# A decoder layer in one program: the expert stage's loops written out on four engines

## The chip, the cores and the metric

One core of a Trainium2 chip runs the whole program. The metric is the device time of one execution in microseconds. The core's engines are TensorE (PE, with its weight loads shown as PEld), VectorE (DVE), ScalarE (ACT), GpSimd (POOL) and SyncE (SP); each runs its own stream of instructions, and they meet through semaphores.

## The reference, cut to what matters

The layer takes 32 batches of 128 tokens with 512 features and does three steps, each with a layer norm ahead of it and a residual behind it: a differential attention, a cross attention, and a mixture of experts. The change concerns the last one:

```python
logits = jnp.where(old_to_new[None, :] == -1, -jnp.inf, x @ gate_weight.T)
top_v, top_i = jax.lax.top_k(softmax(logits), 8)
...
xb = jnp.zeros((E, CAP + 1, H)).at[flat_e, pos_c].set(x[tok])   # E = 48 experts, CAP = 192 slots
gu = jnp.einsum('ech,eoh->eco', xb[:, :CAP], gate_up_proj)      # 512 -> 2 x 192
g, u = jnp.split(gu, 2, axis=-1)
out = jnp.einsum('eci,ehi->ech', silu(g) * u, down_proj)        # 192 -> 512
final = jnp.zeros_like(x).at[tok].add(y * w[:, None])
```

## The kernel before

The program has two stages. The **batch stage** works through 32 batches (attention, cross attention, routing), six of them in flight at once, and scatters normalised token rows into a table in HBM, 192 slots for each of 48 experts. The **expert stage** then works through the 48 experts. For an expert, SP loads its gate and up weights (`gu_sb`, L437), its 192 rows in two parts (`rows`, a piece of `arena`, L455 and L457) and the first part of its down weights (`dn_sb`, L443). Every product is formed from a high and a low part of each operand: ACT copies the rounded high part, DVE subtracts to get the low part, and PE sums high by high, high by low and low by high.

The expert stage is staggered in turns. In one turn PE does three things, in this order: 36 matmuls of 128x192 for the gate and up product of one expert ("up", L1403), 8 transposes of the rows of the next expert ("turn", L1419), and 10 matmuls of 128x512 for the down product of the expert before ("down", L1437). DVE and ACT do the splits and activations that go with each. POOL adds the results into the output in HBM with two indirect DMAs per expert (L690); before the adds of an expert it waits until both adds of the expert before it have landed. POOL's instructions of this stage are written out already.

Two turns make a trip (even and odd expert, with buffers to match). On PE, ACT and DVE the function `expert_turns` writes out the first three trips (pairs 0 to 2), loops over pairs 3 to 23 with `Fori` (21 trips, 42 turns), and writes out two more. In the loop the pair number stands in a register: wait values and addresses that depend on it are made by register instructions, and each trip ends with a compare and branch (L400). SP has a loop of its own over pairs 1 to 22 (L551), in which it waits for DVE to finish the low part of an expert's gate and up weights (`split_done`), and then issues the load of the weights of two experts on, both row loads of the next expert, and the down weights. The batch stage has a loop of the same kind in `turns` (L385).

Of the kernel before, what the change touches and what calls it, by code (L numbers as in the profile page):

```python
# [27 lines left out]
E = 48  # L28
# [58 lines left out]
def decoder_layer(nc, x, ctx_rows, ctx_t, mask, weights, lambdas, subln, gate, gate_up, down_proj,  # L87
# [9 lines left out]
    with stack:  # L97
# [291 lines left out]


        ESKEW = {"gather": 0, "turn": 1, "up": 2, "down": 3}
        EPAIRS, EFIRST, ELAST = (E + 4) // 2, 3, E // 2

        def expert_turns(eng, turn):
            def trip(pair):
                for j in range(2):
                    turn({k: Batch(pair, j - s, E) for k, s in ESKEW.items()})
            for pair in range(EFIRST):
                trip(pair)
            with eng.Fori(EFIRST, ELAST) as pair:  # L400
                trip(pair)
            for pair in range(ELAST, EPAIRS):
                trip(pair)

        LOW_PIECES, HIGH_PIECES = 4, 2
# [10 lines left out]
        def _(sp):  # L416
# [17 lines left out]
            def load_gate_up(e):  # L434
                if e.back(2).exists():
                    sp.wait_ge(wgu_v.sem, wgu_v.after(e.back(2), "low"))
                sp.dma_start(gu_sb[:, e.parity, :, :], gate_up[bass.ds(e.index * P, P), :, :])\  # L437
                  .then_inc(d_gu[e.parity], 16)

            def load_down(e):  # L440
                if e.back(2).exists():
                    sp.wait_ge(wdn_v.sem, wdn_v.after(e.back(2), "low"))
                sp.dma_start(dn_sb[:, e.parity, :], down_proj[bass.ds(e.index * P, P), :])\  # L443
                  .then_inc(d_dn[e.parity], 16)
# [99 lines left out]
            def split_done(k):  # L544

                sp.wait_ge(wgu_v.sem, wgu_v.after(k, "low"))
# [1 line left out]
            load_gate_up(Batch(1, 0, E))  # L548
            load_gate_up(Batch(1, 1, E))
            load_rows(Batch(1, 0, E))  # L550
            with sp.Fori(1, E // 2 - 1) as pair:  # L551
                for off in range(2):
                    k = Batch(pair, off, E)
                    split_done(k)
                    load_gate_up(k.next().next())
                    load_rows(k.next())
                    load_down(k)
# [150 lines left out]
        def _(act):  # L708
# [107 lines left out]
            def expert_turn(b):  # L816
# [30 lines left out]
                if u.exists():  # L847
# [5 lines left out]
                    copy(dn_high[:, u.parity, 0, :], dn_sb[:, u.parity, :], wdn_a)  # L853
                    copy(dn2_high(u), dn2_raw(u), wdn_a)
            expert_turns(act, expert_turn)

        @block.vector
# [637 lines left out]
```

## Time and profile before

| what | value |
|---|---|
| median of 3 runs | 1058.58 us (1058.12 to 1059.19) |
| profiled execution, its own time | 1056.41 us |
| its span, first to last instruction | 1054.5 us |
| mean granted TensorE clock | 0.989 |
| PE busy over the span | 1014.9 us, 96% |
| DVE, ACT, POOL busy | 832.8, 625.0, 556.1 us |
| turns of the expert stage inside the PE loop | 42, from 715.24 to 1023.10 us |

The profile is one execution. The busy time of PE is that of matmuls whose ends are modelled, so a busy PE is not one at its peak. Times of rows are microseconds from the start of the span. The profile does not count register, branch and semaphore instructions as busy; where they are shown, it is under a queue's name (PEldq, ACTq, DVEq, SPq).

### The profile page before, as it was taken

How to read it: one execution, taken by the hardware profiler on the slowest of the kernel's cores; microseconds unless marked ns; L12 is line 12 of the kernel's file. 1: busy time of each engine (PE TensorE's matmuls, PEld its weight loads, DVE VectorE, ACT ScalarE, POOL GpSimd, SP SyncE). 2: the span in 40 equal slices, each digit the busy share in tenths (PEclk: the TensorE clock that was granted, in tenths of full speed). 3: DMA queues.
4: the chain of work that ended last, by engine and by line, in shares of the span. 5: the costliest groups of instructions: out<-in, count | busy, mean ns of one | idle time of the engine just before them, and what ended most of it. 6: DMA issues, size and time to landing. Idle time of an engine off the chain costs nothing.

```text
span 1054.5 us, 24037 instructions
## 1 busy us (share of the span) xinstructions
PE 1014.9 (96%) x6564; PEld 833.4 (79%) x6564; DVE 832.8 (79%) x2255; ACT 625.0 (59%) x1751; POOL 556.1 (53%) x565
## 2 busy tenths in 40 slices
PE   5999999999999999999999997899999999999994
PEld 3787878877877877877878875688888888888883
DVE  5678878878878878878878875478888888888883
ACT  4555555455455455455455453177787777877772
POOL 3225377765665665665666666724343443434434
PEclk9999999999999999999999999899999999999997
DMA  7999675643412211212212514169999999999994
GB/s 291 370 309 242 215 279 208 236 151 124 149 57 63 88 50 61 88 50 62 87 50 63 198 42 170 44 204 259 245 265 252 256 257 248 264 248 260 259 216 68
DMA packets 90652, 185.84 MB, mean 176 GB/s; under 512 B 23944, under 2 KB 24072, under 8 KB 89713
## 3 DMA queue, kind: packets, MB, share of 16 engines
q1 hardware_dynamic: 59232, 145.13, 43.3%
q0 software_dynamic: 31376, 40.20, 16.8%
q8 instruction: 20, 0.33, 0.1%
q14 instruction: 24, 0.19, 0.1%
HBM read 116.04 MB, written 122.00 MB: 226 GB/s over the span
## 4 chain that ended last, share of the span: by engine, by line
PE 71%; issue 8%; POOL 8%; DMA 5%; DVE 5%; ACT 2%; POOLq 0%; SPq 0%; DVEq 0%; ACTq 0%
PE ps L1247 24%; PE ps L1403 15%; PE ps L1437 9%; PE ps L1232 8%; POOL slot_records L597 4%; PE ps L1237 4%; DMA layer_out<-qk_both,slot_table 3%; PE ps L1419 3%; PE ps L1274 2%; PE ps L1345 2%; PE ps L1378 2%; POOL rstd L612 1%; DVE qk_both L1069 1%; POOL layer_out L690 1%; DMA gu_sb<-in_weights 1%
## 5 line engine op out<-in xcount | busy, mean ns | idle before, releaser
L597 POOL DMA_INDIRECT slot_records<-row,slot_idx x240 | 244.4, 1018 | 84.6 <-issue 53.5
L690 POOL DMA_INDIRECT layer_out<-qk_both,slot_table x96 | 144.9, 1510 | 217.7 <-DMA layer_out<-qk_both,slot_table 190.2
L612 POOL TENSOR_TENSOR rstd<-mv,neg_half 128x1 f32<-128x1 f32 x96 | 62.8, 654 | 111.7 <-DVE mv L987 72.7
L1247 PE MATMUL ps<-w_high,xn_high 128*128 128x512 f32 x384 | 113.3, 417 | 0.7 <-ACT xn_high L711 0.7
L746 ACT ACTIVATE arena<-ps,neg_max 128x128 f32<-128x128 f32 x256 | 90.1, 378 | 31.3 <-DVE neg_max L979 31.3
L1247 PE MATMUL ps<-w_low,xn_high 128*128 128x512 f32 x384 | 107.2, 401 | 0.0
L1247 PE MATMUL ps<-w_high,xn_low 128*128 128x512 f32 x384 | 106.9, 400 | 0.0
L711 ACT ACTIVATE xn_t<-ps 128x512 f32<-128x512 f32 x64 | 38.3, 599 | 107.3 <-PE ps L1232 107.2
L1403 PE MATMUL ps<-w_high,w_low 128*128 128x192 f32 x576 | 87.8, 274 | 0.0
L1403 PE MATMUL ps<-w_low,w_high 128*128 128x192 f32 x576 | 87.7, 274 | 0.0
L1403 PE MATMUL ps<-w_high 128*128 128x192 f32 x576 | 86.8, 272 | 0.4 <-DVE w_low L1154 0.4
L1154 DVE TENSOR_TENSOR w_low<-gu_sb,w_high 128x1536 fp32r<-128x1536 f32 x48 | 84.5, 1760 | 2.9 <-ACT w_high L711 1.4
L1403 PEld LDWEIGHTS ps<-w_high 128*128 128x128 f32 x576 | 79.2, 191 | 7.5 <-issue 1.0
L1437 PE MATMUL ps<-w_high 128*128 128x512 f32 x192 | 80.7, 421 | 2.2 <-DVE w_high L1154 2.1
L1247 PEld LDWEIGHTS ps<-w_low,xn_high 128*128 128x128 f32 x384 | 70.4, 190 | 14.0
L1247 PEld LDWEIGHTS ps<-w_high,xn_low 128*128 128x128 f32 x384 | 70.3, 190 | 13.7
L657 POOL TENSOR_TENSOR arena<-qk_both 128x256 f32<-128x256 f32 x64 | 46.4, 745 | 61.4 <-DVE qk_both L1069 61.4
L1232 PEld LDWEIGHTS ps<-ident,arena 128*128 128x128 f32 x392 | 43.4, 142 | 43.2 <-ACT arena L711 13.9
L1403 PEld LDWEIGHTS ps<-w_low,w_high 128*128 128x128 f32 x576 | 75.9, 192 | 0.0
L1403 PEld LDWEIGHTS ps<-w_high,w_low 128*128 128x128 f32 x576 | 75.9, 192 | 0.0
L1437 PE MATMUL ps<-w_high,w_low 128*128 128x512 f32 x192 | 75.9, 395 | 0.0
L1232 PE MATMUL ps<-ident,arena 128*128 128x128 f32 x392 | 62.2, 283 | 13.5 <-ACT arena L758 8.9
(164 smaller groups left out, 2477.1 us busy)
## 6 DMA issues: line engine op xcount, KB each, us to landing
gu_sb<-in_gate_up SPq DMA_DIRECT2D x48, 768.0 KB, 5.3
slot_records<-arena SPq DMA_DIRECT2D x6, 3366.0 KB, 21.6
arena<-slot_records SPq DMA_DIRECT2D x48, 280.5 KB, 4.9
dn_sb<-in_down_proj SPq DMA_DIRECT2D x48, 256.0 KB, 5.5
arena<-in_x SPq DMA_DIRECT2D x32, 256.0 KB, 2.8
x_res<-in_x SPq DMA_DIRECT2D x32, 256.0 KB, 2.9
ctx_t_sb<-in_ctx_t SPq DMA_DIRECT2D x32, 256.0 KB, 3.6
ctx_sb<-in_ctx_rows SPq DMA_DIRECT2D x32, 256.0 KB, 4.1
```

What stands on the lines that cost most here:

```text
L597: pool.indirect_dma_start(out=records, out_offset=bass.IndirectOffsetOnAxis(ap=slot_idx_of(s)[:, k:k + 1], axis=0), in_=row_of(s), in_offs ...
L612: pool.tensor_tensor(rstd[:, :], mv[:, 1:2], neg_half[:, 0:1], ALU.pow).then_inc(steps.sem, 1)
L657: pool.tensor_tensor(qk_rot[:, g, 1, :], qk_cos[:, g, 1, :], qk_sin[:, g, 0, :], ALU.add).then_inc(rope_p.sem, 1)
L690: pool.indirect_dma_start(out=out, out_offset=bass.IndirectOffsetOnAxis(ap=slot_table[0:PART[h], 2 * d.index + h:2 * d.index + h + 1], axi ...
L711: act.activation(dst, src, ACT.Copy).then_inc(steps.sem, 1)
L746: last = act.activation(probs[:, s, h, :], blocks(banks_s[:, s, :])[:, h, :], ACT.Exp, bias=neg_max[:, s, h:h + 1], accum_out=prob_sum[:, ...
L1154: return dve.tensor_tensor(dst, src, high.bitcast(FP32), ALU.subtract)
L1232: last = pe.transpose(blocks(bank)[:, c, :], src(c), ident[:, :])
L1237: last = pe.matmul(dst, left(c), right(c), start=(c == 0), stop=(c == n - 1))
L1247: last = pe.matmul(dst, left[:, c, :], right[:, m, c, :], start=(n == 0 and c == 0), stop=(n == 2 and c == KC - 1))
L1403: last = pe.matmul(dst, left[:, u.parity, k, cols], right[:, u.parity, k, :], start=(n == 0 and k == 0), stop=(n == 2 and k == KC - 1))
L1437: last = pe.matmul(dst, left[0:n, d.parity, 0, part(h)], right[0:n, d.parity, 0, :], start=(i == 0), stop=(i == len(pairs) - 1))
```

## The change

The loop of `expert_turns` goes: all 26 trips are written out on PE, DVE and ACT, with constants in place of registers. SP's loop over pairs 1 to 22 becomes a Python loop, so its instructions are written out too. The order of the instructions on every engine stays, the batch stage keeps its loop, and POOL is not touched.

```diff
-        EPAIRS, EFIRST, ELAST = (E + 4) // 2, 3, E // 2
+        EPAIRS = (E + 4) // 2
 
         def expert_turns(eng, turn):
             def trip(pair):
                 for j in range(2):
                     turn({k: Batch(pair, j - s, E) for k, s in ESKEW.items()})
-            for pair in range(EFIRST):
-                trip(pair)
-            with eng.Fori(EFIRST, ELAST) as pair:
-                trip(pair)
-            for pair in range(ELAST, EPAIRS):
+            for pair in range(EPAIRS):
                 trip(pair)
...
-            with sp.Fori(1, E // 2 - 1) as pair:
+            for pair in range(1, E // 2 - 1):
                 for off in range(2):
```

## Rows read from the trace of the kernel before

**Rows 1.** The page's first part: busy time and share of the span, by engine.
```profile
PE 1014.9 (96%) x6564; PEld 833.4 (79%) x6564; DVE 832.8 (79%) x2255; ACT 625.0 (59%) x1751; POOL 556.1 (53%) x565
```

**Rows 2.** Windows: length, busy (count) by engine, clock, DMA share, GB/s.
```profile
33.00:252.00 219.00, 217.64 (x1345) 175.38 (x1344) 174.06 (x546) 120.90 (x415) 120.42 (x137) 1.00 0.74 244
700.50:707.83 7.33, 7.33 (x56) 6.41 (x55) 6.33 (x13) 5.60 (x12) 3.91 (x2) 1.00 0.88 214
707.83:715.24 7.41, 7.41 (x56) 6.45 (x55) 6.38 (x12) 5.64 (x12) 3.11 (x2) 1.00 0.80 257
715.24:1023.10 307.86, 307.86 (x2270) 268.77 (x2269) 268.06 (x504) 235.31 (x463) 124.37 (x84) 1.00 0.97 255
1023.10:1030.41 7.31, 7.31 (x55) 6.40 (x54) 6.46 (x12) 5.61 (x12) 3.48 (x4) 1.00 0.55 96
```

**Rows 3.** Waits, 715.24 to 1023.10: total us, times, longest.
```profile
POOL layer_out L690 <- DMA layer_out<-qk_both,slot_table: 171.0, 42, 5.9
...
DVE qk_both L1191 <- PE ps L1437: 22.9, 42, 0.6
...
POOL layer_out L690 <- ACT qk_both L713: 4.0, 13, 0.3
```

**Rows 4.** Timeline of POOL at the end of the program.
```profile
1040.82 1.56 POOL L690 DMA_INDIRECT layer_out<-qk_both,slot_table  x1 [2.87 <-DMA layer_out<-qk_both,slot_table]
...
1047.02 1.56 POOL L690 DMA_INDIRECT layer_out<-qk_both,slot_table  x1 [2.91 <-DMA layer_out<-qk_both,slot_table]
```

**Rows 5.** Line 400, the loop's own instructions: ns min/median/max.
```profile
L400 PEldq COMPARE_BRANCH  x21: 76/208/209, 727.6 to 1020.8; - x21
...
L400 DVEq COMPARE_BRANCH  x21: 50/56/62, 732.5 to 1025.7; - x21
```

**Rows 6.** Timeline of DVE in the loop, then behind it: start, us.
```profile
804.65 1.76 DVE L1154 TENSOR_TENSOR w_low<-gu_sb,w_high 128x1536 fp32r<-128x1536 f32 x1
...
807.05 0.69 DVE L1154 TENSOR_TENSOR w_high<-arena,w_high 64x512 fp32r<-64x512 f32 x1
...
1017.28 1.76 DVE L1154 TENSOR_TENSOR w_low<-gu_sb,w_high 128x1536 fp32r<-128x1536 f32 x1
```

**Rows 7.** Timeline of SP's loads, in its loop and then behind it.
```profile
806.65 0.33 SPq L437 DMA_DIRECT2D gu_sb<-in_gate_up  x1
807.31 0.33 SPq L455 DMA_DIRECT2D arena<-slot_records  x1
807.84 0.49 SPq L457 DMA_DIRECT2D arena<-slot_records  x1
...
1019.07 0.34 SPq L455 DMA_DIRECT2D arena<-slot_records  x1
1019.46 0.50 SPq L457 DMA_DIRECT2D arena<-slot_records  x1
```

**Rows 8.** Line 457, the second row load, 715.24 to 1023.10.
```profile
DMA to landing us min/median/max: 3.7/5.7/6.4
```

**Rows 9.** Timeline of PE in the loop: a down product, a turn's transposes.
```profile
808.09 0.50 PE L1437 MATMUL ps<-w_high 128*128 128x512 f32 x1
...
814.50 0.60 PE L1419 MATMUL ps<-ident,arena 128*128 128x128 f32 x4
```

**Rows 10.** DMA queues, 33 to 252: packets, MB, share of 16 engines.
```profile
GB/s 392 375 382 334 395 377 316 207 192 196 311 204 275 303 250 183 54 296 396 313 237 308 108 220 325 118 191 244 306 113 160 322 141 162 120 296 110 73 185 258
...
q8 instruction: 10, 0.16, 0.3%
q14 instruction: 14, 0.11, 0.2%
```

**Rows 11.** DMA queues, 765 to 1020: packets in all, and every queue.
```profile
DMA packets 25680, 65.24 MB, mean 256 GB/s; under 512 B 3347, under 2 KB 3347, under 8 KB 25680
...
q1 hardware_dynamic: 17877, 51.52, 66.1%
q0 software_dynamic: 7803, 13.72, 31.4%
```

**Rows 12.** DMA queues, 700.5 to 723: instruction packets.
```profile
q8 instruction: 2, 0.03, 0.6%
q14 instruction: 2, 0.02, 0.2%
```

## The prediction

> **What bounds the kernel now.** I read the page first: PE is busy for 96% of the span [rows 1]. An average says little about one stage, so I cut the expert stage into windows whose edges are the first up matmul of a turn. The loop's 42 turns take 307.86 us, and PE is busy for all of it, at a granted clock of 1.00 [rows 2]. One turn is 307.86 / 42 = 7.330 us. The reader should see that nothing else is full there: DVE works 268 of the 308 us, ACT 235, POOL 124. The list of waits for the same stretch names POOL, ACT and DVE as waiting, DVE for PE once a turn, and no matmul of PE at all [rows 3]. So inside the loop PE sets the pace, and what loop code costs DVE, ACT or SP is hidden unless it delays PE.
>
> Two things lie close behind PE. POOL waits once per expert for its own adds to land, 171 us in 42 waits [rows 3]. And the DMA engines show a share of 0.97 [rows 2]. Behind the loop the order turns round: POOL's last two experts start 1047.02 − 1040.82 = 6.20 us apart, each after a wait for the adds before it [rows 4], so the last microseconds are POOL's chain of adds.
>
> **What the change takes away on PE.** The trace of before has the price of written-out turns, because the trips at both ends are written out. The turn before the loop that is free of a late load takes 7.33 us, and the first one behind it 7.31 [rows 2]. (The one from 707.83 takes 7.41; it is the last before the loop, with the start-up loads still crowded, and I don't use it as a price.) The loop's turn is 7.330. So the gain is 0.000 to 0.020 us per turn, 0 to 0.84 us in 42; I take the middle, 7.32, and get 42 × 0.010 = **−0.4 us**. That seems small beside a compare and branch of 208 ns on PE's queue, 21 times [rows 5], which would be 4.4 us if PE's array stood still for it. It does not: in the window of 307.86 us no idle time is left [rows 2]. The matmuls queued ahead cover the branch; were that cover gone, its full price of 4.4 us would show, and it would already show in 7.330.
>
> **What it takes away on DVE, ACT and SP.** The register instructions before waits and addresses go. I cost that at nothing, since PE covers these engines: DVE has 307.86 − 268.06 = 39.8 us free in the stretch, ACT 72.6 [rows 2]. What it does move is the loads. In the loop DVE ends the low part of the gate and up weights at 804.65 + 1.76 = 806.41 [rows 6], and SP issues the second row load at 807.84 [rows 7], 1.43 us later. Behind the loop, with constants, the same end is 1017.28 + 1.76 = 1019.04 [rows 6], the next load starts 0.03 us later and its follower 0.39 us after that [rows 7]. With one gate-up load ahead that makes 0.03 + 0.39 + 0.39 = 0.8 us in place of 1.43: rows land about 0.6 us earlier. Their slack is small: issued at 807.84, landed 5.7 us later in the median and 6.4 at most [rows 8], so at 813.54 to 814.24, for transposes that start at 814.50 [rows 9]. Slack 0.26 to 0.96 now, some 0.9 to 1.6 then. It buys no time, as PE does not wait for these rows today, but it matters for the next term. For the end of the program I keep two bounds: POOL's adds could follow the earlier loads, −0.6 us, or not at all, 0. I take 0, since POOL's pace in the loop is held by the adds themselves [rows 3].
>
> **What it adds: instruction packets.** Written-out code must be brought in by DMA. Between 33 and 252 us, where the batch stage is written out, queue q8 moved 10 packets and q14 moved 14 [rows 10]; from 765 to 1020, inside the expert loops, neither appears [rows 11]. PE and PEld executed 1345 + 1344 = 2689 instructions in the former window [rows 2], 269 per packet of q8, and I read q8 as PE's. A turn has 54 + 54 of them (2270 + 2269 over 42), and 40 turns are newly written out: 4320 / 269 = 16 packets. Likewise DVE, ACT and POOL executed 1098 between 33 and 252, 78 per packet of q14; the expert turns have (504 + 463) / 42 = 23 on DVE and ACT, so 40 × 23 / 78 = 12, with SP's perhaps 15. A packet of q8 holds one DMA engine for 0.003 × 16 × 219 / 10 = 1.05 us, one of q14 for 0.50 us [rows 10].
>
> What do they cost? Lower bound, nothing: the turn from 700.50, early in a stretch of 22.5 us with two packets of each queue [rows 12], took 7.33 us like the rest. Upper bound: a packet of 1.05 us lies wholly ahead of the row load on one engine, and rows are as late as they ever are, with 0.26 + 0.6 = 0.86 us of slack; then PE waits 1.05 − 0.86 = 0.19 us, and 16 × 0.19 = 3.0 us. With the median slack of 1.56 us it waits for nothing. I take 0. For the adds the bound is that the DMA engines are really full: 16 × 1.05 + 15 × 0.50 = 24 us of one engine's time, spread over 16 engines, 1.5 us. A share of 0.97 would speak for that, but these engines moved 255 GB/s in the loop [rows 2] and up to 396 in a slice of the written-out batch stage [rows 10], so the share holds packets that wait on each other rather than engines at their limit. I take 0 here too.
>
> **Sum.** The profiled execution has a span of 1054.5 us and a time of 1056.41, 1.9 us around the span, which the change doesn't touch. 1056.41 − 0.4 = 1056.0. The median of the runs, 1058.58, lies 2.2 us above the profiled time, and the prediction is for such a median: 1058.58 − 0.4 = **1058.2 us**. The three runs spread over 1.1 us, so a change below about 0.2%, 2.1 us, can't be told from none.
>
> **Rivals.**
> 1. *The row loads come late (slower).* Each of PE's 16 packets falls on an engine that still has rows to deliver, and the transposes wait. For it: the tight slack [rows 8, 9]. Against it: the loads start earlier, and a packet must meet the slowest engine. It decides once a packet costs PE (2.1 + 0.4) / 16 = 0.16 us. Price: +3.0, less the 0.4, so 1061.2.
> 2. *The adds pay for the packets.* The chain of adds, which sets the end [rows 4], is the bound, and every engine-microsecond counts: +1.5, less the 0.4, so 1059.7; no measurable change. For it: 171 us of waits on adds [rows 3]. Against it: in the loop POOL also waited 13 times for ACT [rows 3], so it is not always behind.
> 3. *Control code holds PE up after all (faster).* DVE's last low part ends at 807.05 + 0.69 = 807.74 [rows 6] and the down product that needs it starts at 808.09 [rows 9]; several register instructions of PE's queue stand between. If part of these 0.35 us is waiting that constants remove, say 0.15 per turn, the gain is 42 × 0.15 = 6.3: 1052.3. Against it: the written-out turn behind the loop still took 7.31 [rows 2], and would have to be 7.18.
> 4. *The loop's branches fetch code (faster).* Were a packet of 1.05 us brought in at each of 20 backward branches, and PE stopped for it, 21 us would come back: 1037.6. Against it stands the window without one instruction packet [rows 11]: the loop's code stayed where it was. The Trainium skill has this rule (Runtime: NRT & Kernel Launch, Instruction fetch mechanics): a taken branch whose target lies outside the two pages at hand stalls for a fetch, which is why written-out code is preferred. By the rule the 21 us; by the row the 0.4. No row here shows such a stall in this stage.
>
> **How the numbers follow.** Forecast 0.62, adds 0.15, late rows 0.13, control code 0.08, fetching branches 0.02. Faster by over 0.2% are the last two, 0.10; slower is late rows, 0.13; the rest, 0.77, is within 0.2%. The forecast's own bounds are 1058.58 − 0.84 − 0.6 = 1057.1 up to the adds' 1059.7. For the range I add the spread of the runs, 1.1 us, below, to 1056.0, and above I take in rival 1 with its whole price: **1056.0 to 1061.4**.
>
> **What would show each step.** The windows of the changed kernel should have 42 turns between 306.9 and 308, PE busy throughout, no wait of the transposes on a load; some 16 packets more on q8 and 12 to 15 more on q14; the gap from the end of the gate-up low part to the second row load near 0.8 us; POOL's last two experts again 6.2 us apart. The prediction is wrong if waits of L1419 on row loads appear (rival 1), if POOL's wait for its adds grows above 171 / 42 = 4.1 us per expert and the end moves away from PE's last matmul (rival 2), or if the turn drops below 7.25 (rival 3).

## The result, and the profile after

The changed kernel takes 1078.22 us in the median of 6 executions (1068.01 to 1086.17), the kernel before on the same chip 1058.88 (6 executions, 1057.38 to 1065.99): a ratio of 1.0143, 95% interval 1.0106 to 1.0179. The forecast was 1058.2, at most 1061.4; the change made the kernel slower. Executions more than 1.5% above the fastest of their kernel are left out of the ratios, here and below, so where a kernel's times spread widely the ratio is milder than the medians.

The profiled execution of the changed kernel is its fastest, 1068.01 us with a span of 1066.1, against 1056.41 and 1054.5 before: 11.6 us more. So the rows below explain 11.6 us; no trace was taken of the executions around the median, which lose 19.3 us. The page of the changed kernel gives the busy times, and the DMA queues of the whole span:

```profile
PE 1019.9 (96%) x6564; PEld 836.7 (78%) x6564; DVE 830.5 (78%) x2255; ACT 624.1 (59%) x1751; POOL 560.8 (53%) x565
...
q8 instruction: 38, 0.62, 0.2%
q14 instruction: 37, 0.30, 0.1%
```

Beside [rows 1], PE, still 96% busy, says nothing of the loss. The windows do, cut at the first up matmul of a turn as in [rows 2]: length, busy time (count) of PE, PEld, DVE, ACT and POOL, granted clock, DMA share, GB/s. Line numbers of the changed kernel are four lower than before: L686 is L690 there.

```profile
714.77:766.06 51.29, 51.29 (x379) 44.80 (x378) 44.19 (x84) 38.40 (x76) 19.54 (x12) 1.00 0.97 249
766.06:778.32 12.26, 9.42 (x55) 7.61 (x54) 6.70 (x12) 5.32 (x11) 4.50 (x2) 0.78 0.78 208
778.32:786.47 8.15, 8.10 (x55) 7.09 (x54) 6.61 (x12) 5.74 (x11) 4.50 (x2) 0.91 0.69 147
786.47:799.29 12.82, 9.42 (x56) 7.61 (x54) 6.56 (x12) 7.21 (x13) 5.83 (x4) 0.77 0.80 206
799.29:807.07 7.78, 7.78 (x55) 6.86 (x54) 6.23 (x12) 4.59 (x12) 3.42 (x3) 0.94 0.82 211
814.40:1034.24 219.84, 219.84 (x1621) 192.03 (x1620) 190.08 (x360) 168.04 (x331) 88.84 (x60) 1.00 0.99 256
714.77:1034.24 319.47, 313.18 (x2269) 272.40 (x2268) 266.74 (x504) 234.92 (x463) 129.07 (x83) 0.98 0.96 246
```

The 42 turns take 319.47 us instead of 307.86, 11.6 more, and four of them hold it all: 12.26 + 8.15 + 12.82 + 7.78 = 41.01 us, against 4 x 7.33 = 29.32. The 30 turns from 814.40 take 7.328 us each, as before. So nothing became slower everywhere; there was one episode: a few turns running that lose time.

The waits of the same 42 turns (total us, times, longest) name its parts. New beside [rows 3] are ACT's and DVE's waits for adds, and PE's for DVE.

```profile
POOL layer_out L686 <- DMA layer_out<-qk_both,slot_table: 178.8, 42, 6.2
...
ACT qk_both L709 <- DMA layer_out<-qk_both,slot_table: 11.2, 4, 4.1
DVE qk_both L1187 <- DMA layer_out<-qk_both,slot_table: 9.0, 3, 3.3
...
PE ps L1433 <- DVE w_high L1150: 6.2, 2, 3.4
```

ACT (L709) and DVE (L1187) form the weighted product `y` of an expert, in a buffer that the adds of two experts back must have left; now they wait for them. The timelines show where the adds lost their time. POOL first (start, duration, idle time before):

```profile
758.07 1.71 POOL L686 DMA_INDIRECT layer_out<-qk_both,slot_table  x1 [5.63 <-DMA layer_out<-qk_both,slot_table]
760.09 2.90 POOL L686 DMA_INDIRECT layer_out<-qk_both,slot_table  x1 [0.30 <-issue]
769.02 1.56 POOL L686 DMA_INDIRECT layer_out<-qk_both,slot_table  x1 [6.03 <-DMA layer_out<-qk_both,slot_table]
770.88 2.94 POOL L686 DMA_INDIRECT layer_out<-qk_both,slot_table  x1 [0.30 <-issue]
779.18 1.57 POOL L686 DMA_INDIRECT layer_out<-qk_both,slot_table  x1 [5.36 <-DMA layer_out<-qk_both,slot_table]
781.06 2.93 POOL L686 DMA_INDIRECT layer_out<-qk_both,slot_table  x1 [0.30 <-issue]
789.79 1.56 POOL L686 DMA_INDIRECT layer_out<-qk_both,slot_table  x1 [5.80 <-DMA layer_out<-qk_both,slot_table]
791.65 1.43 POOL L686 DMA_INDIRECT layer_out<-qk_both,slot_table  x1 [0.30 <-issue]
```

POOL issues two adds for an expert. The first takes 1.56 us, the second 1.43; but for three experts running (numbers 7, 8 and 9) the second takes 2.9. DVE in the same stretch:

```profile
757.62 0.73 DVE L1150 TENSOR_TENSOR w_low<-h,w_high 128x192 fp32r<-128x192 f32 x2
...
759.93 1.76 DVE L1150 TENSOR_TENSOR w_low<-gu_sb,w_high 128x1536 fp32r<-128x1536 f32 x1
...
768.68 0.74 DVE L1187 TENSOR_SCALAR qk_both<-ps,weight_odd 64x512 f32<-64x512 f32 x1 [3.12 <-DMA layer_out<-qk_both,slot_table]
...
770.76 1.76 DVE L1150 TENSOR_TENSOR w_low<-gu_sb,w_high 128x1536 fp32r<-128x1536 f32 x1 [0.72 <-ACT w_high L707]
...
780.92 1.76 DVE L1150 TENSOR_TENSOR w_low<-gu_sb,w_high 128x1536 fp32r<-128x1536 f32 x1 [0.70 <-ACT w_high L707]
```

Each long issue starts just behind DVE's low part of the gate and up weights: 760.09 − 759.93 = 0.16 us, then 0.12 and 0.14. And each ends a fixed time after it: 762.99 − 761.69 = 1.30 us, 773.82 − 772.52 = 1.30, 783.99 − 782.68 = 1.31. The issue is held until DVE's instruction is nearly over (1.43 − 1.30 = 0.13 us short of its end), and then takes its usual time.

In the kernel before the two never met in the loop: over 40 experts (3 to 42) the second add started 0.35 to 1.8 us ahead of the low part. Its POOL, with the first expert's second add ahead of the loop on top:

```profile
702.46 2.33 POOL L690 DMA_INDIRECT layer_out<-qk_both,slot_table  x1 [0.30 <-issue]
...
764.93 1.56 POOL L690 DMA_INDIRECT layer_out<-qk_both,slot_table  x1 [3.45 <-DMA layer_out<-qk_both,slot_table]
766.79 1.43 POOL L690 DMA_INDIRECT layer_out<-qk_both,slot_table  x1 [0.30 <-ACT qk_both L713]
```

Its DVE:

```profile
701.72 1.76 DVE L1154 TENSOR_TENSOR w_low<-gu_sb,w_high 128x1536 fp32r<-128x1536 f32 x1
...
764.75 1.02 DVE L1154 TENSOR_TENSOR w_low<-ps,w_high 128x512 fp32r<-128x512 f32 x2 [0.22 <-ACT w_high L711]
...
768.05 1.76 DVE L1154 TENSOR_TENSOR w_low<-gu_sb,w_high 128x1536 fp32r<-128x1536 f32 x1
```

The hold stood in the trace of before all the same: the first expert's second add, 0.74 us behind the start of a low part, took 2.33 us. The reader should also see that the first add, at 764.93, started while DVE ran another subtraction, and took its 1.56 us: that one reads PSUM (`ps`). What holds POOL is an instruction with both operands in SBUF. In the trace of before, 36 issues began under a low part taken from PSUM, and 35 of them were longer by 0.01 us at most; the other, 0.18 us longer, began 0.04 us before its end, where DVE's next instruction reads only SBUF.

**Why three running.** ACT's timeline of the changed kernel:

```profile
768.66 0.69 ACT L709 ACTIVATE qk_both<-ps,weight_odd 128x512 f32<-128x512 f32 x1 [3.38 <-DMA layer_out<-qk_both,slot_table]
769.25 1.48 ACT L707 ACTIVATE w_high<-gu_sb 128x1536 fp32r<-128x1536 f32 x1
```

Once adds are so late that ACT waits for them too, one landing (at 768.56) releases both sides. POOL: first add at 769.02, second at 770.88. ACT: product at 768.66, high part of the weights at 769.25; its end releases DVE's low part at 770.76. The one path takes 2.32 us and the other 2.20, so the next second add is held again, and the next.

**What brought the first of the three.** The second add of expert 7 started 8.47 us behind DVE's product of that expert, where in the kernel before no expert from 3 to 43 exceeded 8.14. The adds of expert 6 had landed 5.18 us after the end of their second issue (before: 4.70 at most), and the first add of expert 7 took 1.71 us: it had itself begun at 758.07, under a short low part with both operands in SBUF (the row from 757.62). DVE's low part started 0.98 us behind DVE's next product, before 1.17. Why the landing took 5.18 us the rows don't say. No instruction packet was moved from 750 to 759 us.

**The price for PE.** PE after the transposes of the first late turn (windows as above, down matmuls alone, PE and PEld), and a down product at the usual clock:

```profile
770.06:773.89 3.83, 0.00 (x0) 0.00 (x1) 0.87 0.68 80
773.89:778.32 4.43, 4.43 (x10) 2.60 (x10) 0.50 0.95 316
784.05:786.47 2.42, 2.42 (x10) 1.53 (x10) 1.00 0.83 285
```

PE's transposes and the wait take 3.83 us, where an ordinary turn's transposes take 0.92; then the ten matmuls run at a granted clock of 0.50, the 1.2 GHz level, in 4.43 us instead of 2.42. So the turn's 12.26 − 7.33 = 4.9 us are 2.9 of waiting and 2.0 of clock after it. The clock costs something in the next turn too: it takes 8.15 us without a wait above 0.05 us, at a granted clock of 0.91 in the mean. Over the four turns PE's two waits for DVE make 6.2 us, and most of the other 5.4 us is matmuls at the lower clock.

### The profile page after: what moved, and what is told of

It reads as the page before. It is cut to its first block, busy times and chain, and to the rows that moved or that the text cites. A ratio compares the mean times of both kernels' runs of the same rounds, so it can differ in the third digit from the quotient of the medians.

```text
span 1066.1 us, 22351 instructions
## 1 busy us (share of the span) xinstructions
PE 1019.9 (96%) x6564; PEld 836.7 (78%) x6564; DVE 830.5 (78%) x2255; ACT 624.1 (59%) x1751; POOL 560.8 (53%) x565
## 4 chain that ended last, share of the span: by engine, by line
PE 75%; DMA 8%; issue 6%; POOL 4%; DVE 4%; ACT 2%; SPq 0%; POOLq 0%; DVEq 0%; ACTq 0%
PE ps L1243 29%; PE ps L1399 13%; PE ps L1228 9%; PE ps L1433 8%; DMA layer_out<-qk_both,slot_table 6%; PE ps L1233 5%; PE ps L1270 3%; PE ps L1415 3%; PE ps L1341 3%; PE ps L1374 2%; POOL slot_records L593 2%; POOL layer_out L686 1%; DMA arena<-slot_records 1%; ACT w_high L707 1%; DMA gu_sb<-in_weights 1%
## 5 line engine op out<-in xcount | busy, mean ns | idle before, releaser
L686 POOL DMA_INDIRECT layer_out<-qk_both,slot_table x96 | 149.7, 1560 | 225.1 <-DMA layer_out<-qk_both,slot_table 197.7
L1065 DVE TENSOR_TENSOR qk_both<-ps,rope_tab 128x1024 f32<-128x1024 f32 x64 | 75.1, 1213 | 0.2 <-PE ps L1243 0.2
```

What stands on the lines that cost most here:

```text
L686: pool.indirect_dma_start(out=out, out_offset=bass.IndirectOffsetOnAxis(ap=slot_table[0:PART[h], 2 * d.index + h:2 * d.index + h + 1], axi ...
L1065: dve.tensor_tensor(buf[:, :, :, :].rearrange("p (a g) r f -> p a (g r) f", a=2), qk, rope_tab[:, i, :, :].unsqueeze(2).to_broadcast([P, 2 ...
```

## Experiments

The kernel before ran beside each group on the same chip: 1059.42 us in the median for the first four, 1059.64 for the next, 1059.01, 1059.57 and 1058.23 for the last three groups. "Held" is a second add of over 1.6 us instead of 1.43, between expert 3 and expert 43 of the profiled execution; each run has one profiled execution, so "no held add" is said of that one. A cost in us is a difference of medians. In the three runs that write out only some engines, the helper takes a flag per engine.

**PE alone.**
```diff
...
-            expert_turns(pe, expert_turn)
+            expert_turns(pe, expert_turn, True)
```


> Only PE's expert loop is written out; ACT, DVE and SP keep theirs. Theory P (PE's 16 KB code packets delay POOL's adds until an issue of POOL falls under DVE's 1.76 us low part): like the changed kernel, 1068 to 1086 us, with second add issues of 2.9 us in the profile. Theory D (the written-out DVE, ACT and SP shift the low part and the loads against POOL): like before, 1057 to 1060, no issue of 2.9 us.

Measured: 1065.5 us (1060.54 to 1134.06, 12 executions), ratio 1.0053 [1.0022, 1.0084]. One held add of 2.92 us, and then, from one `y` product to the next, 10.45 and 10.12 us. 38 packets of q8, the changed kernel's number. The median lies between the two expected ranges.

**ACT, DVE and SP, without PE.**
```diff
...
-            with sp.Fori(1, E // 2 - 1) as pair:
+            for pair in range(1, E // 2 - 1):
...
-            expert_turns(act, expert_turn)
+            expert_turns(act, expert_turn, True)
...
-            expert_turns(dve, expert_turn)
+            expert_turns(dve, expert_turn, True)
```


> DVE, ACT and SP written out, PE keeps its loop, so no more packets on q8 than before. Theory D: 1068 to 1086 us with issues of 2.9 us. Theory P: 1057 to 1062. Both at half strength, some executions near 1058 and some at 1068 or more, would say that both push POOL toward the collision.

Measured: 1066.58 us, from 1056.86 to 1083.24 in 12 executions; ratio 1.003 [0.9993, 1.0066]. The profiled execution, 1057.78, has no held add. Line 694 over the loop (duration in ns, min/median/max) shows that:

```profile
L694 POOL DMA_INDIRECT layer_out<-qk_both,slot_table x86: 1422/1497/1732, 715.1 to 1029.7; - x86
```

The times spread as the expectation has it for both at half strength: five at or below 1060, four at 1068 or more. So both halves of the change push towards the episode, neither always; the long executions of this run were not traced.

**Four buffers for `y`, on the changed kernel.**
```diff
...
-                    if d.back(2).exists():
-                        act.wait_ge(d_add[d.back(2).parity], moved(d.back(2), 2))
...
+                    if d.back(4).exists():
+                        act.wait_ge(d_add[d.back(4).parity], moved(d.back(4), 2))
...
```


> The changed kernel with four result buffers in place of two, so that ACT and DVE wait for the adds of four experts back, not two. If the time is lost because a late add holds up ACT and DVE and through them PE, PE's turn stays at 7.33 us even where an issue takes 2.9, and the time is 1056 to 1060. If it is lost elsewhere (late row loads, code that PE lacks), it stays at 1068 to 1086.

Measured: 1075.82 us (1067.76 to 1085.74), ratio 1.0171 [1.0118, 1.0223]: no faster. PE's last matmul starts at 1041.54, as it should with turns of 7.33, but POOL ends late:

```profile
775.29 2.46 POOL L690 DMA_INDIRECT layer_out<-qk_both,slot_table  x1 [0.30 <-issue]
784.30 1.65 POOL L690 DMA_INDIRECT layer_out<-mask_bias,slot_table  x1 [6.55 <-DMA layer_out<-qk_both,slot_table]
...
1060.29 1.43 POOL L690 DMA_INDIRECT layer_out<-mask_bias,slot_table  x1 [0.30 <-issue]
```

Two held adds, at experts 9 and 40, each alone: with ACT no longer released by the same landing, the hold doesn't repeat. But after each, POOL's second add stays behind its `y` product, by 7 to 8 us at first, then 14 and then 20, and catches up nothing while loads run. The chain of adds has no slack: before, an expert's adds took 7.02 us in the mean from the first issue to the last landing, and the next issue follows 0.26 to 0.46 us later, in a turn of 7.33.

**The low part earlier, in the kernel before** (`gu_low` ahead of DVE's two small copies).
```diff
...
+                    left_by(gu_low[:, n.parity, :, :], gu_sb[:, n.parity, :, :],
+                            gu_high[:, n.parity, :, :]).then_inc(wgu_v.sem, 1)
                 if t.exists():
                     dve.wait_ge(d_rows[t.parity], moved(t, 2))
...
-                    left_by(gu_low[:, n.parity, :, :], gu_sb[:, n.parity, :, :],
-                            gu_high[:, n.parity, :, :]).then_inc(wgu_v.sem, 1)
```


> The kernel before, loops and all, with DVE's low part of the gate and up weights moved ahead of the two small copies, so it starts some 0.3 us earlier after y1 (0.9 in place of 1.19). If the distance between POOL's second issue and that low part decides, issues of 2.9 us appear without any written-out code and the time rises to 1065 or more. If code packets are needed, 1057 to 1060.

Measured: 1060.61 us (1057.81 to 1065.62), ratio 1.0001 [0.9975, 1.0026], no held add. Written so, the low part starts 0.92 us behind the `y` product in the median instead of 1.17 in every second turn, and 1.22 us behind it, as before, in the others, since it waits for ACT. That alone did not bring the episode.

**The low part in four pieces, on the changed kernel and on the kernel before.** The edit is the same:
```diff
-                    left_by(gu_low[:, n.parity, :, :], gu_sb[:, n.parity, :, :],
-                            gu_high[:, n.parity, :, :]).then_inc(wgu_v.sem, 1)
+                    for c in range(0, KC, 1):
+                        cs = slice(c, c + 1)
+                        last = left_by(gu_low[:, n.parity, cs, :], gu_sb[:, n.parity, cs, :],
+                                       gu_high[:, n.parity, cs, :])
+                    last.then_inc(wgu_v.sem, 1)
```


> The changed kernel, with DVE's low part of the gate and up weights cut into four instructions of 128x384. Theory (the loss is POOL's second add held behind a 1.76 us instruction of DVE with both inputs in SBUF): an add that meets a piece is held 0.5 us at most, no second add takes over 2.0 us, PE's turns stay at 7.33 and the median is 1058 to 1061, ratio 1.000 to 1.003. Rival (the instruction packets make the adds themselves too slow): still 1068 or more. Second rival (pieces without a gap hold POOL one after the other, as one instruction did): second adds of 2.9 us stay, and the time too.

> The kernel before, loops kept, with the same cut into four. Theory: the kernel before meets the hold seldom, so its median stays at 1058 to 1059.5, with the executions of 1062 and more gone; three more instructions of DVE per expert cost nothing under PE. Rival: the later end of the low part, some 0.2 us, delays SP's loads and the rows come late, over 1061.

Measured: written out 1061.95 us (1055.88 to 1064.1), ratio 1.0016 [0.9994, 1.0039]; with loops 1063.29 (1062.39 to 1066.25), ratio 1.0037 [1.0015, 1.0058]. The first median is just above the 1058 to 1061 expected, its ratio inside the range. With the hold cut to 0.4 us, the written-out kernel stands 1061.95 − 1059.64 = 2.3 us above the kernel before, instead of 19.3, and 1.3 us below the loops with the same cut. POOL of the written-out one (its fastest execution):

```profile
802.99 1.81 POOL L686 DMA_INDIRECT layer_out<-qk_both,slot_table  x1 [0.30 <-DVE qk_both L1187]
```

And DVE, its four pieces in one row:

```profile
802.93 1.96 DVE L1150 TENSOR_TENSOR w_low<-gu_sb,w_high 128x384 fp32r<-128x384 f32 x4
```

The add still starts 0.06 us behind DVE, and loses 0.38 us instead of 1.5. The cut has a price of its own, 1.96 − 1.76 = 0.20 us of DVE per turn. In the loop kernel PE pays it: 24 turns of 7.50 us, where the written-out kernel's 25 take 7.33. The loop kernel's window:

```profile
844.09:1023.97 179.88, 176.81 (x1298) 153.65 (x1296) 157.57 (x360) 134.40 (x265) 72.01 (x49) 1.00 0.94 250
```

And the written-out one's:

```profile
839.22:1022.54 183.32, 183.32 (x1352) 160.20 (x1350) 163.14 (x375) 140.04 (x276) 75.03 (x51) 1.00 0.99 256
```

So my expectation for the loop kernel, no cost, was wrong, and its rival had the wrong cause: all of PE's idle time, 0.13 us a turn, stands ahead of the down product, which waits for DVE's last low part, not for rows. With loops the down product starts 0.33 us behind the end of that part at the least, as before (0.35 [rows 6, 9]); written out, it starts as little as 0.10 us behind it. So DVE's 0.20 us come through in the one and not in the other.

**Four `y` buffers and four pieces together.**

> The changed kernel with four buffers of products (y) and the cut into four. Theory: no hold and no wait of ACT or DVE for adds of two experts back, so the PE turns stay at 7.33 and the median is 1057 to 1060, no better than with the cut alone, since adds end the program. Rival (the adds fall behind by themselves, whatever holds them): POOL lags by more than 10 us at the end and the median is over 1064.

Measured: 1072.94 us (1068.82 to 1077.69), ratio 1.0112 [1.0074, 1.015]. The rival is right: with no second add over 1.81 us POOL's second add is 23 us behind its `y` product by expert 40. Late adds, with short holds of at most 0.4 us, are not regained once nothing makes PE wait for them.

**DVE alone.** The flag of the first run, for DVE.

> The kernel before with only DVE's trips written out. Theory (earlier low part on DVE pushes it into POOL's second add): the low part starts some 0.1 us sooner behind the y1 product, second adds meet it in some executions, median 1059 to 1066, the executions spread over more than 5 us. Rival (it takes the packets of several engines): 1057.5 to 1060, as before.

Measured: 1066.21 us (1056.64 to 1087.4, 12 executions), ratio 1.003 [0.9996, 1.0065]. The median is 0.2 us above the range expected, the spread as expected. The low part starts sooner in every second turn, 1.04 us behind the `y` product instead of 1.17, and as before, 1.22, in the others. Two adds of 3.0 us were held, 0.08 and 0.07 us behind the start of such a sooner low part (1.06 and 1.11 us); with 1.17 in its place neither would have started behind it by more than 0.01 us, an estimate from these rows. So the theory holds for them. The first came behind a late landing, 5.13 us. There were 29 packets of q14 in the execution, 5 more than before.

**One more copy on DVE ahead of the low part, on the changed kernel.**
```diff
+                    dve.tensor_copy(eps_sum[:, 2 * t.parity:2 * t.parity + 2],
+                                    rows[:, t.parity, :, bass.ds(t.index + DM, 1)]
+                                    .rearrange("p h o -> p (h o)"))
                     settled(dve)
```


> The changed kernel with one more copy of 128x2 on DVE ahead of the low part of the gate and up weights (into a buffer that nothing reads). Theory (timing decides: the second add must start before the low part does): the low part starts 0.2 us later, the add has 0.2 us more room, fewer executions meet the hold, median 1060 to 1070 though DVE has more to do. Rival (the packets slow the adds, and the hold is a by-product): 1076 to 1082, as changed.

Measured: 1087.98 us (1078.81 to 1105.61), ratio 1.0241 [1.0207, 1.0274]. Both were wrong, it is slower still; the profile, of an execution of 1099.17 us, has nine held adds, experts 7 to 9 and 13 to 18. DVE shows why it can't help in the episode: it waits 0.77 us for ACT's high part there, so the copy moves nothing. Why the run is slower than the changed kernel it does not show.

```profile
849.75 0.33 DVE L1201 COPY weight_odd<-arena 128x2 f32<-128x2 f32 x1
850.85 1.76 DVE L1150 TENSOR_TENSOR w_low<-gu_sb,w_high 128x1536 fp32r<-128x1536 f32 x1 [0.77 <-ACT w_high L707]
```

**Rows loaded sooner, on the changed kernel.**
```diff
+                    load_rows(k.next())
                     split_done(k)
                     load_gate_up(k.next().next())
-                    load_rows(k.next())
```


> The changed kernel with the two row loads of an expert issued ahead of SP's wait for the low part, some 2 us sooner. Theory: this leaves DVE's low part and POOL's second add where they are, so the hold stays, 1068 to 1082. Rival (it is the loads released by DVE that crowd the adds and make them late): 1057 to 1062.

Measured: 1101.46 us (1100.7 to 1115.85), ratio 1.0433 [1.0389, 1.0476]. Both ranges were missed; the holds stay, as the theory said, but it put nothing for the loads. Loads moved ahead onto the adds are the worst of all: the landing after the second issue of an expert whose second add wasn't held (3 to 43) took 4.32 us in the mean, against 3.77 in the changed kernel and 3.72 before. Held adds and the waits that follow:

```profile
POOL layer_out L686 <- DMA layer_out<-qk_both,slot_table: 197.4, 40, 6.3
ACT qk_both L709 <- DMA layer_out<-qk_both,slot_table: 50.8, 26, 4.3
...
PE ps L1433 <- DVE w_high L1150: 29.9, 20, 3.7
```

**The down parts ahead, with the rows sooner and without.** ACT and DVE do both parts of the down weights before those of the gate and up weights.
```diff
...
+                    left_by(dn_low[:, u.parity, 0, :], dn_sb[:, u.parity, :], dn_high[:, u.parity, 0, :])\
+                        .then_inc(wdn_v.sem, 1)
+                    dve.wait_ge(wdn_a.sem, wdn_a.after(u, "high2"))
+                    left_by(dn2_low(u), dn2_raw(u), dn2_high(u)).then_inc(wdn_v.sem, 1)
                 if n.exists():
...
                             gu_high[:, n.parity, :, :]).then_inc(wgu_v.sem, 1)
...
-                    left_by(dn_low[:, u.parity, 0, :], dn_sb[:, u.parity, :], dn_high[:, u.parity, 0, :])\
-                        .then_inc(wdn_v.sem, 1)
-                    dve.wait_ge(wdn_a.sem, wdn_a.after(u, "high2"))
-                    left_by(dn2_low(u), dn2_raw(u), dn2_high(u)).then_inc(wdn_v.sem, 1)
```


> The changed kernel with the rows loaded sooner, as in the run before, and with ACT's and DVE's parts of the down weights ahead of those of the gate and up weights. Theory: the 1.76 us low part starts some 1.3 us later, so the second add nearly always starts first; what it can meet instead is a down part of 0.68 us; PE's turns stay at 7.33, median 1056 to 1060, at or below the kernel before. Rival (the gate and up loads, released 1.3 us later, crowd the adds of the next expert): over 1065.

> The changed kernel with both down parts ahead of the gate and up weights on ACT and DVE, the row loads where they were (the run before the last had the rows moved too, and gave 1069). Theory: after a landing the second add now meets the second down part, a hold of 0.5 us that repeats, so 1058 to 1064; the rows moved sooner cost the rest of those 10 us. Rival (the order costs it by itself): 1067 or more.

Measured: with the rows sooner 1069.25 us (1067.36 to 1073.82), ratio 1.0108 [1.0088, 1.0129]; without 1072.9 (1069.03 to 1074.91), ratio 1.0121 [1.0095, 1.0148]. Both theories missed, and the ranges of both rivals hold, that the order costs it by itself among them. The second add now meets a down part. POOL of the run with the rows sooner:

```profile
850.12 1.57 POOL L686 DMA_INDIRECT layer_out<-qk_both,slot_table  x1 [3.23 <-DMA layer_out<-qk_both,slot_table]
851.99 1.93 POOL L686 DMA_INDIRECT layer_out<-qk_both,slot_table  x1 [0.30 <-issue]
```

And DVE, 0.07 us ahead of the second issue, which loses 1.93 − 1.43 = 0.5 us:

```profile
851.92 0.69 DVE L1150 TENSOR_TENSOR w_high<-arena,w_high 64x512 fp32r<-64x512 f32 x1
```

Of the 38 experts from 5 to 42, 29 lose time so with the rows sooner, and 17 without. So with no second add over 1.95 us there the time is 10 and 13 us above the kernel before: a short hold paid often can cost nearly as much as a long one paid seldom. That it is these holds, and not the order by itself, is not shown. That the rows explained the first of the two results was wrong.

**Two pieces, on the changed kernel.** The edit of the four pieces, with steps of two.

> The changed kernel with the low part of the gate and up weights in two instructions of 128x768. Theory: a hold of at most 0.9 us instead of 1.6, so a result between the cut into four and the changed kernel, 1060 to 1068. Rival (any hold starts the episode, whatever its length): 1075 or more.

Measured: 1074.99 us (1071.35 to 1079.21, 4 executions), ratio 1.0145 [1.0122, 1.0169]. Between, but hardly below the changed kernel: the theory's 1060 to 1068 was missed, and the rival's 1075 all but reached. The profiled execution, 1079.21, has six held adds running. POOL's timeline there:

```profile
828.75 2.20 POOL L686 DMA_INDIRECT layer_out<-qk_both,slot_table  x1 [0.31 <-issue]
835.91 1.56 POOL L686 DMA_INDIRECT layer_out<-qk_both,slot_table  x1 [4.96 <-DMA layer_out<-qk_both,slot_table]
837.77 2.20 POOL L686 DMA_INDIRECT layer_out<-qk_both,slot_table  x1 [0.30 <-issue]
```

And DVE's two pieces, shown as one row:

```profile
828.69 1.83 DVE L1150 TENSOR_TENSOR w_low<-gu_sb,w_high 128x768 fp32r<-128x768 f32 x2 [0.78 <-ACT w_high L707]
```

The hold is 0.77 us, half the instruction, and POOL's next expert comes 9.0 to 9.3 us later, against 10.2 to 10.9 in the changed kernel with the whole instruction.

**One down part ahead, on the changed kernel and on the kernel before.** DVE as below; ACT makes the same part's high copy ahead of that of the gate and up weights.
```diff
...
+                    left_by(dn_low[:, u.parity, 0, :], dn_sb[:, u.parity, :], dn_high[:, u.parity, 0, :])\
+                        .then_inc(wdn_v.sem, 1)
                 if n.exists():
...
                             gu_high[:, n.parity, :, :]).then_inc(wgu_v.sem, 1)
...
-                    left_by(dn_low[:, u.parity, 0, :], dn_sb[:, u.parity, :], dn_high[:, u.parity, 0, :])\
-                        .then_inc(wdn_v.sem, 1)
```


> The changed kernel with one part of the down weights (128x512, on ACT 0.5 us, on DVE 0.7 us) moved ahead of the gate and up weights on both engines. Theory (the run of late turns feeds itself because the landing of an add releases POOL's issues and ACT's product alike, and the second add then starts 0.1 us behind the low part; 0.1 us is the point from which it decides): after a landing the low part starts some 0.5 us later than the add, so no two turns running hold an add by over 1 us, median 1056 to 1061. Rival (any lateness of the adds costs as much, the hold only adds to it): 1068 or more, as in the run with rows and both down parts moved.

> The same order of the down part in the kernel before, with its loops. Theory: the hold was rare there, so nothing is gained, 1057 to 1061, and the written-out kernel with this order stands within 2 us of it. Rival (the loops' later loads push rows or low parts over PE's need once the low part starts 0.7 us later): 1063 or more.

Measured: written out 1064.0 us (1059.72 to 1067.93), ratio 1.0038 [1.0017, 1.0058]; with loops 1061.45 (1057.44 to 1063.7), ratio 1.0007 [0.9984, 1.0029]. No run of long holds is left: no second add of experts 3 to 43 takes over 1.94 us. The written-out kernel stands 2.5 us above the loops with the same order and 4.4 above the kernel before, instead of 19.3; what is left are short holds by the down part, ten in the profile. Its median is above the 1061 that I expected and below the rival's 1068, and that with loops is just above its 1061. With the packets and POOL's code of the changed kernel, three quarters of the loss are gone. The edit changes two things at once, though: when the low part starts after a landing, and what the second add then meets, 0.7 us instead of 1.76. So it doesn't show the repetition by itself.

**Code without the change: POOL alone.** `settled` increments a semaphore that nothing waits for.
```diff
+                for _ in range(24):
+                    settled(pool)
                 if d.back(1).exists():
                     pool.wait_ge(d_add[d.back(1).parity], moved(d.back(1), 2))
```


> The kernel before, all loops kept, with 24 semaphore increments per expert on POOL ahead of its wait for the adds, where it idles for 3 us or more: code to be brought in, and nothing else. Theory (the packets of code widen the landing times, and that alone brings the second add behind DVE's low part now and then): some 9 more packets of q14, second adds of over 2 us in some executions, median 1061 to 1067, as with one engine written out. Rival (packets do nothing, the moved loads and low parts do): 1057.5 to 1060.5, as before. If the increments take longer than POOL's idle time, the result says nothing of either.

Measured: 1058.26 us (1055.44 to 1071.78, 12 executions), ratio 0.9987 [0.9966, 1.0009]. The queue moved 8 packets more than before (24):

```profile
q14 instruction: 32, 0.26, 0.1%
```

No held add. The rival is right: eight packets of this queue left the median where it was. One of the 12 executions took 1071.78 us, and in the profile two second adds started 0.03 us behind the low part without being held, so that they shift nothing at all is not shown.

**SP's loop alone.**

> The kernel before with only SP's loop written out: few packets more, but the loads issued up to 0.4 us sooner. Theory (packets decide): 1058 to 1061. Rival (sooner loads crowd the adds): 1063 or more.

Measured: 1060.66 us (1056.77 to 1063.98), ratio 1.0019 [0.9999, 1.0038], no held add, one packet more. That is not told apart from no change.

**Two unequal pieces, on the changed kernel** (first 128x384, then 128x1152; the lines are those against the run with two equal pieces).
```diff
...
-                    for c in range(0, KC, 2):
-                        cs = slice(c, c + 2)
+                    for cs in (slice(0, 1), slice(1, KC)):
```


> The changed kernel with the low part of the gate and up weights in two pieces again, the first 128x384, the second 128x1152. Theory (the second add falls some 0.1 to 0.2 us behind the start, so what counts is the length of the first piece, a hold of 0.4 us, not the number of pieces): 1059 to 1064, as with the cut into four. Rival (an add that comes free between pieces is held by the second one all the same): second adds of 2.9 us, 1072 or more.

Measured: 1064.04 us (1058.95 to 1073.37, 12 executions), ratio 1.0062 [1.0033, 1.009]. With as many pieces as the run of 1074.99, the holds are those of the four pieces, 1.73 to 1.81 us for the add, and POOL's experts in the run of holds (13 to 18) come 6.9 to 8.4 us apart. The median is at the top of the range expected, and no second add took the rival's 2.9 us. The place at which the add meets DVE sets the price.

No run was faster than the kernel before by more than the measurement tells.

## Why the prediction was wrong, point by point

**The step that failed** is the term for the adds. I named POOL's chain of adds as the second bound and then bounded its loss by the time of packets on the DMA engines, 1.5 us at most. The chain also holds 3 us of issuing on POOL, and that I took as fixed. It isn't: the issue of a second add can be held by a DVE instruction, 1.5 us at a time, and the hold repeats. The loss is 19.3 us, thirteen times the bound. Four pieces instead of one instruction, with the same packets and the same order of loads, took the cost against the kernel before from 19.3 to 2.3 us; that is shown, as is the size of the hold by pieces (2.9, 2.2 and 1.8 us for the add), and two pieces of unequal length tell it from the number of instructions. The repetition is read from one landing that releases both sides (2.32 and 2.20 us); the run with four `y` buffers agrees, as its holds stand alone.

**"Costed at nothing, since PE covers these engines"** failed with it. DVE's 40 us of idle time [rows 2] cover its work, but when its instruction starts matters to POOL. The rows showed the neighbours already: the low part runs from 804.65 to 806.41 in the loop [rows 6], and POOL's second add ahead of it, which the prediction doesn't name, starts at 803.73: 0.9 us later, and they meet.

```profile
803.73 1.43 POOL L690 DMA_INDIRECT layer_out<-qk_both,slot_table  x1 [0.30 <-issue]
```

The trace of before even had a held add, of 2.33 us, at the first expert.

**PE's own turns.** 7.328 us instead of the 7.32 that I took: a gain of some 0.1 us in 42 turns, not 0.4. No fetching branch came to light (rival 4). Nor did control code (rival 3) in the changed kernel; but the 0.35 us that the rival points at are partly of the loop's code, as the pair with four pieces shows: 0.33 us at the least with loops, 0.10 without, worth 0.17 us a turn once DVE has 0.20 us more to do.

**The packets.** 18 more of q8 (forecast 16) and 13 more of q14 (12 to 15): right, and q8 is PE's, since PE alone brings the 18. The adds landed hardly later in the mean for them: 3.77 us after the end of a second issue that wasn't held, before 3.72. That they cost nothing by themselves is borne out by the median for 8 of q14 on POOL; for the 18 of q8 it stays open, as PE's loop can't be written out without them.

**The loads.** The second row load follows the low part by 0.92 us in an ordinary turn (898.10 to 899.02; forecast 0.8, before 1.43), rows landed in 6.1 us in the median instead of 5.7 [rows 8], and the transposes never waited for them. Rival 1 was wrong: it decides nowhere. (The range takes it in to 1061.4, though its own sum is 1061.2; nothing hangs on that.)

**Rival 2** had the right place, POOL's wait for its adds, but not the mechanism: 178.8 / 42 = 4.3 us per expert, hardly more than 4.1.

**What the prediction called its test** ("the end moves away from PE's last matmul") hardly happened in the changed kernel, 13.3 us from the end of PE's last matmul to the end of the span instead of 11.4, since the two `y` buffers make PE wait for POOL; with four it did, 23.7 us.

**What stays open** is what starts the episode. PE alone and DVE alone each show a hold in the execution profiled; POOL's code and SP's loads alone don't. The number of packets doesn't order them (5 of q14 with DVE, 8 without such a hold on POOL). A sooner low part takes some of the margin with DVE alone (0.1 us in the turns of the two holds) and in the changed kernel (0.2 us), but PE alone gets there without one, and the low part moved by 0.25 us in the kernel before doesn't. Even the kernel before has executions of over 1062 us on some chips. The margin that has to be lost was, over experts 3 to 42, 0.35 us at the least in the execution profiled, and 1.11 us in the median; in the changed kernel it was 0.95, or 1.07 without the three held adds. What the holds in the changed kernel, with PE alone and the first with DVE alone share is a landing of 5.0 to 5.2 us one or two experts ahead, where the kernel before had 4.70 at most between experts 3 and 43. It doesn't suffice: with loops and one down part ahead a landing took 5.5 us, and nothing was held. What makes a landing late, the runs don't settle.

## What to carry to other kernels

A chain of waits that takes as long as the bound (7.3 us of adds in a turn of 7.33) is a second bound: ask of every engine whose timing a change moves, not whether it has idle time, but whom its long instructions can hold. Where DVE works on two SBUF operands beside POOL's indirect DMAs, look up in the timeline how far the issue stands from the start of the longest such instruction; a short first piece capped the price here where they met. And if one event releases both sides, a single meeting repeats: take the two paths from that event apart before you count on one lost microsecond being one lost microsecond.

## What the runs showed of the hardware

An indirect DMA that POOL issued here was held while DVE ran a subtraction with both inputs in SBUF, up to 0.10 to 0.13 us before its end: 1.43 us became 2.90 to 3.01 under one instruction of 1.76 us, 2.20 with two pieces, 1.81 with four. Under instructions that take an input from PSUM it was not (0.02 us at most). An issue that started first, or up to 0.04 us behind, kept its time; from 0.05 us on it was held. DVE's instruction kept its 1.76 us.

The Trainium skill has this (SBUF — State Buffer, "Who interferes with whom"): a DVE instruction with two SBUF inputs contends with a GpSimd instruction that reads SBUF, and the contention is an exclusive lock. The rows agree, with 0.02 us lost at most under PSUM operands and 1.5 under SBUF ones. The same section infers that a tensor_tensor leaves the generation of descriptors alone; for an indirect DMA with its offsets in SBUF these rows say otherwise, if its issue on POOL is that generation, which no row names.

PE's granted clock fell from 1.00 (2.4 GHz) to 0.50 (1.2 GHz) during a wait of 2.84 us and stood there for the whole down product behind it; it was at 1.00 again in the down product of the next turn. That cost 2.0 us in the one turn and 8.15 − 7.33 = 0.8 us in the next, on top of the wait.
